# Attention passes of two graph layers: ScalarE makes all message pieces of a half unit, and the gathers lose four of their waits

## What was changed

`PIECES` becomes `HALF_U * H`. In layer 1 that is 4 * 4 = 16 as before. In layer 2 it goes from 16 to 4 * 8 = 32: ACT makes the pieces of all four chunks of the last half unit, and `OWN`, the chunks of it that DVE weighs itself, goes from 2 to 0, so DVE's last `weigh` of a batch falls away (its `weighted` count is then given by the third one). In both layers POOL no longer waits, ahead of groups 3, 4, 6 and 7 of a batch, for the turned scores, ends, joins and tops of the batch before. The waits that guard the buffers stay.

```diff
@@ -1619,7 +1619,7 @@
     W, R, E = H * (HD + 1), B * H, U * P
     GROUPS, HALF_U = B // RUN, U // 2
     TURN, QUERY_BANKS = 2, 4
-    PIECES = 16
+    PIECES = HALF_U * H
     OWN = HALF_U - PIECES // H
     REDUCED = 1 if bias is None else 2
     index = k.slot_index
@@ -1748,15 +1748,6 @@
                             pool.wait_ge(weighted, b * 4 + (n * 2 + h + 1))
                             if n == h == 1:
                                 pool.wait_ge(pieced, b * PIECES + PIECES)
-                        if not first:
-                            if g == 3:
-                                pool.wait_ge(s_full, b)
-                            if g == 4:
-                                pool.wait_ge(ends_full, b)
-                            if g == 6:
-                                pool.wait_ge(joins_full, b)
-                            if g == 7:
-                                pool.wait_ge(top_full, b)
                         pool.sem_inc(gathering, 1)
                         for j in range(g % 4 * RUN, (g % 4 + 1) * RUN):
                             pool.indirect_dma_start(
```

## The computation

```python
def _L1_gnn_ref(h, ...):                      # 4 heads of 64
    q_att = einsum('nhd,rhde->rnhe', q, relation_att); v_msg = einsum('nhd,rhde->rnhe', v, relation_msg)
    attn_score = sum(q_att[etype, col_idx] * k[row_idx], axis=-1)
    score = attn_score * (relation_pri[etype] / SQRT_DK)
    m = segment_max(score, col_idx, num_segments=n)
    ex = exp(score - m[col_idx])
    alpha = ex / segment_sum(ex, col_idx, num_segments=n)[col_idx]
    agg = segment_sum(alpha[..., None] * v_msg[etype, row_idx], col_idx, num_segments=n)
    ...

def _L2_gnn_ref(h, efeat, src, dst, ...):     # 8 heads of 32
    score = einsum('ehd,ehd->eh', Q[dst], K[src]) / sqrt(HD)
    score = score + relu(efeat @ W1 + b1) @ W2 + b2          # the bias of an edge
    m = segment_max(score, dst, num_segments=n)
    ex = exp(score - m[dst])
    alpha = ex / segment_sum(ex, dst, num_segments=n)[dst]
    out = segment_sum(alpha[:, :, None] * V[src], dst, num_segments=n).reshape(n, D)
    return out @ Wo + bo
```

## The kernel as it stood

| | before |
|---|---|
| median of 3 | 10102.1 us (10097.02 to 10105.33) |
| profiled execution | 10099.05 us, span 10097.4 us |
| gathers of `attention_pass` (L1762) | first starts at 3230.5 us, last at 7031.7 us, 1,728 in all |
| layer 1, 3500 to 4500 us | 602 gathers; PE busy 734 us, DVE 741, ACT 280, POOL 609; DMA share 0.63, granted clock 0.87 |
| layer 2, 6000 to 7000 us | 563 gathers; PE busy 710 us, DVE 746, ACT 248, POOL 557; DMA share 0.62, granted clock 0.86 |
| edge bias loads of layer 2 (L1705) | 5489.3 to 7022.5 us |

### One profiled run, no edit

The page is one execution under the profiler, slowest core; times in us unless marked ns, Lnnn a source line. Parts: engine busy times, 40 slices in busy tenths (PEclk is TensorE's granted clock), DMA queues, the critical chain, the costliest instruction groups (busy, mean ns, idle before and its releaser), DMA issues. The chain is left out here.

```text
span 10097.4 us, 146756 instructions
## 1 busy us (share of the span) xinstructions
PE 6556.0 (65%) x32829; PEld 4763.5 (47%) x32830; DVE 4894.0 (48%) x11572; ACT 2475.4 (25%) x6682; POOL 4285.8 (42%) x3847
## 2 busy tenths in 40 slices
PE   8834444435798777777384777776398366666698
PEld 4423333333465555554272555555386244444466
DVE  4453333325322777776315777777311444444433
ACT  6712222212221222222121222222222111111233
POOL 0038888870001666653203555554101466666100
PEclk9966777766898898888696888888699667666799
DMA  4259888881133666664143666665232333334100
GB/s 143 66 127 168 165 165 166 167 143 60 60 153 128 175 181 181 181 180 98 63 119 99 178 171 177 177 174 148 81 101 93 87 100 100 101 97 103 28 9 19
DMA packets 642071, 1245.04 MB, mean 123 GB/s; under 512 B 112333, under 2 KB 407085, under 8 KB 630964
## 3 DMA queue, kind: packets, MB, share of 16 engines
q0 software_dynamic: 318896, 752.06, 31.4%
q1 hardware_dynamic: 323076, 491.89, 16.3%
HBM read 995.43 MB, written 248.10 MB: 123 GB/s over the span
## 5 line engine op out<-in xcount | busy, mean ns | idle before, releaser
L1762 POOL DMA_INDIRECT rows<-l_kv,index_staged x1728 | 1728.0, 1000 | 1715.8 <-issue 701.0
L891 POOL DMA_INDIRECT gcn_sums<-out,target x806 | 1311.9, 1628 | 297.1 <-issue 146.2
L1868 PE MATMUL sum<-messages,hot 128*128 128x260 f32 (+1 forms) x3456 | 1152.4, 478 | 217.8 <-DVE messages L2082 74.7
L2609 POOL DMA_INDIRECT rows<-l_h,index_staged x864 | 917.0, 1061 | 569.1 <-issue 500.8
L1868 PEld LDWEIGHTS sum<-messages,hot 128*128 128x128 f32 x3456 | 733.5, 229 | 399.2 <-issue 194.6
L909 PE MATMUL g<-same,hot 128*128 128x128 f32 x1612 | 320.0, 387 | 911.5 <-DVEq L958 672.6
L1845 PE MATMUL q<-queries,spread 128*128 x5184 | 788.9, 302 | 141.5 <-issue 87.1
L909 PEld LDWEIGHTS g<-same,hot 128*128 128x128 f32 x1612 | 307.9, 297 | 936.1 <-issue 936.1
L2709 PE MATMUL sum<-messages,hot 128*128 128x259 f32 x1728 | 685.5, 554 | 98.0 <-DVE sums L2841 75.9
L1845 PEld LDWEIGHTS q<-queries,spread 128*128 128x128 bf16 x5184 | 537.7, 108 | 363.8 <-issue 219.2
L1996 DVE TENSOR_TENSOR rows<-q,rows 128x512 f32<-128x512 f32 x864 | 569.0, 682 | 176.7 <-DMA rows<-l_kv,index_staged 143.9
(11 more groups left out here) (427 smaller groups left out, 11777.5 us busy)
## 6 DMA issues: line engine op xcount, KB each, us to landing
window<-gcn_rows SPq DMA_DIRECT2D x806, 128.0 KB
rel<-slot_rel SPq DMA_DIRECT2D x324, 256.0 KB
l_kv<-stage SPq DMA_DIRECT2D x26, 2048.0 KB
src_row<-in_src_row SPq DMA_DIRECT2D x62, 832.0 KB
first_part<-in_L_ffn_first SPq DMA_DIRECT2D x32, 1030.0 KB
rows<-l_kv,index_staged POOLq DMA_INDIRECT x1728
edge_attr<-in_attr SPq DMA_DIRECT2D x124, 208.0 KB
first_part<-in_L_ffn_first SPq DMA_DIRECT2D x32, 514.0 KB
```

Source lines behind the costliest of these rows:

```text
L891: pool.indirect_dma_start(out=copies[m], out_offset=bass.IndirectOffsetOnAxis(ap=target[:, u, j:j + 1], axis=0), in_=out[:, u, j, :], in_o ...
L1762: pool.indirect_dma_start(out=rows[:, u * 2 + n, j, :], out_offset=None, in_=table, in_offset=bass.IndirectOffsetOnAxis(ap=staged[:, u, n ...
L1868: ins = pe.matmul(sum_ps[g % 2][:, 0:W], hot[:, n, j, :], messages[:, n, j, :, :].rearrange("p h d -> p (h d)"), start=r == 0, stop=r == R ...
L2609: pool.indirect_dma_start(out=rows[:, u * 2 + n, j, :], out_offset=None, in_=table, in_offset=bass.IndirectOffsetOnAxis(ap=staged[:, u, n ...
```

## On the chip

Run time went up by 9.4%.

| | before | after |
|---|---|---|
| median | 10103.71 us (8 runs, 10079.96 to 10120.38) | 11055.65 us (8 runs, 11049.66 to 11080.76) |
| ratio, 95% interval | 1 | 1.0944, [1.093, 1.0957] |
| span of the profiled execution | 10097.4 us | 11047.5 us |
| gathers in 1000 us of layer 1 / one batch | 602 / 26.6 us | 448 / 35.7 us |
| gathers in 1000 us of layer 2 / one batch | 563 / 28.4 us | 423 / 37.8 us |

The changed kernel is 952 us slower, 9.4%. A batch takes 9.1 us longer in layer 1 and 9.4 us longer in layer 2; 54 batches of each make about 1000 us. From its first gather to its last, the pass of layer 1 takes 465 us longer and that of layer 2 463 us, so nearly the whole loss lies in the two passes. (The windows of layer 2 are 6000 to 7000 us before and 6200 to 7200 us after.

The account below looks back on a forecast made before the run. Layer 2 was taken as bound by SyncE's queue, layer 1 by VectorE's wait for gathered rows. Gains of perhaps 5 us and 38 us made 43 us less: 10060 us, range 10005 to 10112 us.

Parts of the forecast that it names:

- the gathers crowding the DMA engines: Rival: gathers in one run crowd out lane numbers and penalties; layer 2 1 us a batch slower, 10156 us; slower chance 0.17.
- SyncE's own issues get slower: Layer 2, part of the crowding rival: SyncE's issues slow down, 1 us more a batch, with DMA share already 0.63.
- the four waits as pure delay: Layer 1: without the four waits, the last groups of gathers start two to four microseconds sooner.
- VectorE's wait for rows should vanish: Layer 1: VectorE's wait for gathered rows, 83.6 us in 1000 us or 2.2 us a batch, should nearly vanish.
- 38 us should be kept in layer 1: Layer 1 gain: 0.9 us a batch sure to be on the path, 0.7 kept, 54 x 0.7 = 38 us.
- 0.7 us less: Layer 1: the part of the 0.9 us a batch on the path that was taken as kept.
- priced layer 2's gathers at nothing: Layer 2: SyncE's queue has no slack and fills the 28.4 us batch; the forecast has no gain from gathers there.
- TensorE's turn of the scores waits for VectorE in layer 1: Layer 1: TensorE stood idle ahead of turning the scores, waiting for VectorE, in 28 of some 37 batches.
- the row of 32.5 us: Layer 1 profile row: TensorE idle 32.5 us ahead of the scores' turn, used to put 0.9 us a batch on the path.
- The pieces: Layer 2: VectorE's 0.69 us multiply leaves each batch; ScalarE, idle over two thirds of the time, gets about 3.48 us more.
- the 37 us: Layer 2: VectorE's multiply removed, 54 x 0.69 = 37 us, nearly none expected as gain because VectorE waits for lane numbers.
- the 5 us that I allowed: Layer 2: the gain perhaps kept from the 37 us of removed VectorE multiplies.

## Looking back

### Why the prediction was wrong

**The main cause.** While GpSimd issues gathers with only 0.30 us between them, completions of TensorE reach the engines that wait for them microseconds late: some come out one by one during the run, the rest when it stops. The four removed waits had been stops in the run, placed just where a completion of TensorE lies on the path of the batch. Without them one batch of layer 2 reads: scan at 6511.40, through ends, joins, tops and `weigh` to the first gather at 6525.87 (14.5 us), then the run of gathers, with the scores turned at 6531.43 and seen at 6548.82 (23.0 us), together 37.4 us where 28.4 were taken before. The turned scores took 17.4 us from matmul to scan, against 3.3 us before. In layer 1 the scores are less late (3.7 us from matmul to scan in the median, 2.4 before), but the turned one-hot rows were copied 11.4 us after their matmul started, and sums added 8.8 us after theirs. With the waits alone removed and nothing else changed, the kernel took 11071 us beside 10118 for the kernel before.

The kept traces record when the counts changed by which TensorE reports a step done. The median time from the recorded end of the matmul to that change, in 6000 to 7000 us (layer 2), us:

| kernel | turned scores | turned joins | time of the kernel |
|---|---|---|---|
| before | 2.7 | 3.1 | 10104 |
| changed | 17.0 | 0.0 | 11056 |
| waits alone removed | 17.1 | 0.0 | 11071 |
| changed, a quarter of the bytes | 17.0 | 0.0 | 11094 |
| before, waits ended by VectorE's signals | 5.9 | 4.4 | 10548 |
| changed, breaks at its own landings | 0.0 | 0.0 | 10494 |
| changed, wait for the scores back | 3.1 | 7.9 | 10646 |

Some changes are missing in the records, about a third of them for the joins with the breaks.

**It is not the data traffic.** I had named the gathers crowding the DMA engines as the way to a slower kernel, at 1 us a batch in layer 2 and 10156 us. With a quarter of the bytes in each gather the DMA share fell from 0.47 to 0.18, the turned scores still took 17.4 us, and the time was 11094 us. The direction of that rival came true, by another mechanism and at eighteen times its price (952 us against 54). One part of it did happen, that SyncE's own issues get slower: the 16 bias loads of a batch took 31.1 us in place of 21.9.

**It is the unbroken run, not what the breaks wait for.** With breaks added to the changed kernel that only waited for GpSimd's own gathers to land, the turned scores were out at once and the time fell to 10494 us. What that kernel still loses is VectorE's wait for late rows, 256 us in 1000 of layer 1 against 84 in the kernel before. With waits at the old four places that ended when TensorE was given the step, and not when it had done it, the time was 10548 us. With the wait for the scores alone put back it was 10646 us, and the joins had become 7.7 us late.

**The failed step.** The prediction took the four waits as pure delay: "without the four waits the last groups of gathers start two to four microseconds sooner", so VectorE's wait for rows should vanish and 38 us should be kept in layer 1. The wait did vanish, from 83.6 to 1.0 us in 1000 us of layer 1. What the step left out is that the waits had a second effect, to let TensorE's completions out: without them the turned scores of layer 2 came 17.4 us after their matmul started, and a batch of layer 1 took 9.1 us longer instead of 0.7 us less. It was visible in the profile before. At 6211.53 the matmul that turns the scores starts, a job of 0.30 us, and its reader starts at 6214.87, after the gathers have stood still for 2.37 us. TensorE's small matmuls were seen about three microseconds late before too: the joins start at 6221.56 in the kernel before and ScalarE reads them at 6224.32. I saw a short job and a late reader, and did not ask what held it. I also priced layer 2's gathers at nothing, since SyncE's queue seemed to fix the length of a batch; the removed waits cost 9.4 us a batch there as well.

**Steps that held in part.** That VectorE's wait for rows would vanish came true. So did the reading that TensorE's turn of the scores waits for VectorE in layer 1, though the row of 32.5 us that was given for it names no engine: in 27 of 38 turns of that layer the matmul starts 0.10 us after VectorE's reduce ends. But the turn's start was not what held the batch; its late completion was. The pieces: VectorE loses 0.69 us a batch in layer 2 and ScalarE gains 3.4 us; I expected almost none of the 37 us to be kept, because VectorE would only wait longer for the lane numbers. With the pieces alone changed, that wait grew from 55.1 to 78.1 us in 1000, and the ratio was 1.0023 [1.0009, 1.0038]. Not even the 5 us that I allowed came; the sign of this small term was wrong too.

**Where the delay lies.** Perfetto Trace Analysis in the Trainium skill, section "Tensor Engine Instruction (MATMUL, LD_WEIGHTS)", says that the start of a matmul in a profile is the start of its operand read, that its end is an estimate, and that the write receipt and the spread of the semaphore lie behind it, outside what is shown. This case agrees: the matmul ends at 6531.73 in the record, its count changes at 6548.73 and its reader starts at 6548.82. SBUF — State Buffer in the Trainium skill, section "Who interferes with whom", says that TensorE and ScalarE never wait on anyone for SBUF's ports. No run here shows where the completions were held, so none contradicts it about the ports; but whoever takes from it that gathers cannot slow TensorE's work down is refuted here by 952 us.

**What stays open.** Whether TensorE itself stood still or only its signals did is not settled: the records show its matmuls starting in their usual rhythm during the run, and the ends are modelled. In the changed kernel SyncE's queue was held beside it and let go at the same moment: most of its steps took 0.70 us each until 6548.6, and the turned scores were out at 6548.73. That speaks for something the engines share, but does not name it. Nor is it settled whether it is GpSimd's issuing of the gathers or the DMA engines' handling of them, since the run with fewer bytes kept the number of gathers and of rows (the packets in its record fell from 80 to 32 a gather, and the hold stayed). Fewer rows in each gather were not tried.

### What to carry to other kernels

A wait that no data needs may be pacing. Before taking it out, look in the timeline at what completes during it: if a short matmul has a reader that starts microseconds late, and starts when another engine has just paused, the pause is doing work. When GpSimd issues many gathers, put stops into the run where a completion of TensorE is on the critical path, ended by that completion. Of the kernels run here, four such stops were the fastest (10104 us); three stops for the gathers' own landing also let completions out, but paid for it with late rows (10494 us).

### What the runs showed of the hardware

- Completions of TensorE were late during back-to-back gathers, up to 17.4 us for a matmul of 0.30 us; the ones held to the end of a run came 2 to 3 us after its last gather was issued. Signals from VectorE and ScalarE passed at once in the same stretches: in layer 1 of the changed kernel the joins' first scan follows ScalarE's copy of the ends at once, in the middle of a run of gathers:

```profile
4025.10 0.20 ACT L1778 ACTIVATE ends<-small 1x64 f32<-1x64 f32 x1
4025.33 0.43 DVE L2033 TENSOR_TENSOR_SCAN merged<-link,ends 1x136 f32<-1x136 f32 x1
...
4025.94 0.95 POOL L1753 DMA_INDIRECT rows<-l_kv,index_staged  x1 [0.30 <-issue]
```

- SyncE's queue is slowed too. The 16 bias loads of a batch took 21.88 us to issue in the kernel before and 31.08 us in the changed kernel:

```profile
6523.20 31.08 SPq L1705 DMA_DIRECT2D bias_rows<-edge_bias  x16
```

  The loads near the end of the run of gathers start 5.6 us apart (6542.30 and 6547.90), the five after 6548.77 start 1.04 us apart. With breaks at the gathers' own landings the 16 took 21.4 us (median). So the queue that seemed to fix the length of a batch in layer 2 was itself slowed by the gathers.

- The hold does not depend on bytes: 17.4 us at 133 GB/s and 17.4 us at 49 GB/s.
